# Blocks of a mixture of experts ordered by batch, with the final normalisations of complete batches placed between the last blocks

## What was changed

- The 26 later blocks are ordered by the first batch that has a row in them, so batch b is complete for any data after 4(b+1)+7 blocks. A prefix sum over 4 x 8 segments replaces that over 8 experts, in `later_blocks` and `later_experts`.
- The shared branch's rows stay in SBUF after their gelu (they were stored and loaded again). GpSimd's DMA adds the two expert rows of each pair onto them (`add_rows`), in place of the sums on TensorE.
- Normalisations of batches 0 to 6 are placed between blocks 29 and 38 and behind them; x1 of every batch is stored into `out`, and the normalised rows of batches 0 to 6 are added there by a DMA (`add_out`). Batch 7 is done last, with x added on VectorE.
- The sums are twice the reference's: the pairs' weights are doubled, the shared branch isn't halved, and the inner normalisation's epsilon is four times as large.
- In `split`, the high part of the hidden values is made by ScalarE instead of VectorE. The block's expert is read once on each engine.

```diff
+TAIL_GROUPS = ((0, 5), (5, 7), (7, 8))
...
+        ub = [X[:, b * T:(b + 1) * T, :] for b in range(RING)]
+        ub += [b2b[:, k * T * D:(k + 1) * T * D].rearrange("p (t d) -> p t d", d=D) for k in range(2)]
+        ub += [zone[:, E * D + k * T * D:E * D + (k + 1) * T * D].rearrange("p (t d) -> p t d", d=D) for k in range(2)]
+        last_y = [stage[:, k * T * D:(k + 1) * T * D].rearrange("p (t d) -> p t d", d=D) for k in range(2)]
+        last_x = stage[:, 2 * T * D:3 * T * D].rearrange("p (t d) -> p t d", d=D)
...
             def store_x1(b):
                 sp.wait_ge(x1_ready, T * (b + 1))
-                sp.dma_start(x1_rows[b], x_rows(b).rearrange("p t d -> p (t d)")).then_inc(x1_stored, 16)
+                sp.dma_start(outrows[b], x_rows(b).rearrange("p t d -> p (t d)")).then_inc(x1_stored, 16)
 
             def step(s):
                 leaving, i, nxt = tokens(s - 1), expert(s), expert(s + 1)
-                if leaving is not None and leaving < RING:
+                if leaving is not None:
...
-            yv = y_rows[0:PAIRS, :].rearrange("(b p t k) d -> b p (t k d)", p=P, t=T, k=2)
+            yv = y_rows[0:PAIRS, :].rearrange("(k b p t) d -> k b p (t d)", k=2, p=P, t=T)
 
             def fetch_u(b):
                 sp.wait_ge(u_stored, 16 * B)
                 sp.wait_ge(gap_ready, B)
...
+                sp.wait_ge(x1_stored, 16 * B)
+                sp.wait_ge(xf_ready, T * B)
+                sp.wait_ge(u_in, 16 * b)
+                if b >= RING + 2:
+                    sp.wait_ge(blocks_ready, 3)
+                sp.dma_start(ub[b].rearrange("p t d -> p (t d)"), ubv[b]).then_inc(u_in, 16)
 
             for j in range(ROWS, NB):
                 if j == EARLY:
...
                 n = j - ROWS - 5
                 if 0 <= n < 2 * B and n % 2 == 0:
                     fetch_u(n // 2)
...
+
+            sp.wait_ge(y_ps, HALVES * NB)
+            sp.dma_start(last_x.rearrange("p t d -> p (t d)"), outrows[B - 1]).then_inc(final_in, 16)
             sp.wait_ge(y_stored[0], 16 * HALVES * ((NB + 1) // 2))
             sp.wait_ge(y_stored[1], 16 * HALVES * (NB // 2))
...
+            for k in range(2):
+                sp.dma_start(last_y[k].rearrange("p t d -> p (t d)"), yv[k, B - 1]).then_inc(final_in, 16)
+            for k in range(2):
+                sp.wait_ge(final_sum, 3 + k)
+                sp.dma_start(out[B - 1].rearrange("(p t) d -> p t d", t=T)[:, 2 * k:2 * k + 2, :],
+                             ub[B - 1][:, 2 * k:2 * k + 2, :]).then_inc(stored, 16)
+            sp.wait_ge(stored, 16 * 2)
+            sp.wait_ge(out_added, 16 * (B - 1))
...
+            g.memset(eps[:, 1:2], 4 * EPS_LN).then_inc(consts_set, 1)
...
+            def keep_places(b):
+                g.wait_ge(placed, PLACES * (b + 1))
+                g.tensor_copy(place_then[:, b - FIRST + 1, :], place_of).then_inc(first_placed, 1)
...
+            def add_rows(b, k):
+                if k == 0:
+                    done = 4 * (b + 1) + E - 1
+                    g.wait_ge(u_gelu, b + 1)
+                    g.wait_ge(y_stored[0], 16 * HALVES * ((done + 1) // 2))
+                    g.wait_ge(y_stored[1], 16 * HALVES * (done // 2))
+                else:
+                    g.wait_ge(tail_in[b], 16)
+                g.dma_start(ub[b].rearrange("p t d -> p (t d)"), yv[k, b], accum_op=ALU.add).then_inc(tail_in[b], 16)
+
+            def add_beta(b):
+                g.wait_ge(tail_gamma, b + 1)
+                g.tensor_tensor(ub[b], ub[b], lngb[:, 1, :].unsqueeze(1).broadcast_to([P, T, D]), ALU.add).then_inc(tail_beta, 1)
+
+            def add_out(b):
+                g.wait_ge(last_normed, T * (b + 1))
+                g.wait_ge(x1_stored, 16 * B)
+                g.dma_start(outrows[b], ub[b].rearrange("p t d -> p (t d)"), accum_op=ALU.add).then_inc(out_added, 16)
+
             for j in range(NB):
                 scatter(j)
                 if j + 4 < NB:
                     gather(j + 4)
...
+                if j == 26:
+                    for b in range(5):
+                        add_rows(b, 0)
+                if j == 27:
+                    g.wait_ge(tail_rows_in, 16 * 2)
+                    for b in range(5):
+                        add_rows(b, 1)
+                if j in (30, 34):
+                    add_rows(5 + (j - 30) // 4, 0)
+                if j in (31, 35):
+                    add_rows(5 + (j - 31) // 4, 1)
+                if j in (34, 35):
+                    add_beta(2 * (j - 34))
+                    add_beta(2 * (j - 34) + 1)
+                if j == 36:
+                    add_beta(4)
+            add_beta(5)
+            add_beta(6)
+            for b in range(B - 1):
+                add_out(b)
...
+            mine = {}
+
+            def fetch_expert(j):
+
+                if j == EARLY:
+                    pe.wait_ge(blocks_ready, 3)
+                mine[j] = pe.value_load(ej_i[0:1, j:j + 1], min_val=0, max_val=E - 1)
+
             def up(j, lo, hi):
 
...
+                e = mine[j]
...
                 if j + 1 < NB:
                     turn(j + 1)
                 down(j - 1, 0)
+                if j + 1 < NB:
+                    fetch_expert(j + 1)
                 down(j - 1, 1)
             down(NB - 1, 0)
...
                     for r in range(2):
                         a.activation(h32[:, m % 2, r * BT:(r + 1) * BT], PS[m][:, r * BT:(r + 1) * BT], ACT.Gelu,
                                      bias=b1T[:, bass.ds(e * NH + 2 * m + r, 1)], scale=tab[:, 0, bass.ds(e, 1)]).then_inc(h_act, 1)
+                    if m == 0 and j >= 2:
+                        a.wait_ge(y_ps, HALVES * (j - 1))
+                    a.wait_ge(h_act, NH * j + 2 * m + 2)
+                    a.activation(hhl[:, j % 2, 2 * m:2 * m + 2, 0, :], h32[:, m % 2, :].rearrange("p (r n) -> p r n", r=2), ACT.Copy,
+                                 scale=tab[:, 1, bass.ds(e, 1)]).then_inc(h_high, 1)
 
             def gelu_shared(b):
...
+                a.wait_ge(u_in, 16 * (b + 1))
+                settle(a)
+                a.activation(ub[b], ub[b], ACT.Gelu).then_inc(u_gelu, 1)
+
+            def roots(k, n):
+                lo, hi = TAIL_GROUPS[n]
+                a.wait_ge((tail_mean, last_mean)[k], T * hi)
+                settle(a)
+                a.activation(sdt[k][:, lo * T:hi * T], mvt[k][:, lo * T:hi * T, 1], ACT.Sqrt, bias=eps[:, 1 + k:2 + k]).then_inc((tail_dev, last_dev)[k], 1)
+
+            def inner_norm(b):
+                a.wait_ge(tail_shift, group_of(b) + 1)
+                settle(a)
+                for t in range(T):
+                    at0 = b * T + t
+                    a.activation(ub[b][:, t, :], ub[b][:, t, :], ACT.Identity, bias=shift_i[:, at0:at0 + 1], scale=cft[0][:, at0:at0 + 1]).then_inc(tail_normed, 1)
+
+            def outer_norm(b):
+                a.wait_ge(last_shift, group_of(b) + 1)
+                settle(a)
+                for t in range(T):
+                    at0 = b * T + t
+                    a.activation(ub[b][:, t, :], ub[b][:, t, :], ACT.Identity, bias=shift_o[:, at0:at0 + 1], scale=cft[1][:, at0:at0 + 1]).then_inc(last_normed, 1)
...
+                if j == 31:
+                    a.preload_act_table(ACT.Sqrt)
+                    roots(0, 0)
+                    a.preload_act_table(ACT.Gelu)
+                if j in (33, 34):
+                    inner_norm(2 * (j - 33))
+                    inner_norm(2 * (j - 33) + 1)
+                if j == 35:
+                    inner_norm(4)
             a.preload_act_table(ACT.Sqrt)
...
+            roots(0, 1)
+            roots(1, 0)
+            inner_norm(5)
+            inner_norm(6)
+            for b in range(5):
+                outer_norm(b)
+            roots(1, 1)
+            outer_norm(5)
+            outer_norm(6)
+            roots(0, 2)
+            inner_norm(7)
+            roots(1, 2)
+            outer_norm(7)
...
             def later_blocks():
 
                 link = chain(v, block_steps, 14)
...
+                n = B - FIRST + 1
+                v.wait_ge(first_placed, n)
+                link(v.tensor_tensor(tops[:, 1:n + 1, :], place_then, first_slot.unsqueeze(1).broadcast_to([P, n, E]), ALU.subtract))
...
+                link(v.tensor_tensor(lens, tops[:, 1:n + 1, :], tops[:, 0:n, :], ALU.subtract))
+                link(v.tensor_tensor_scan(ends, ones_by, lens.rearrange("p c e -> p (c e)"), 0.0, ALU.mult, ALU.add))
...
+                link(v.tensor_tensor(passed_by, later_of(), ends.unsqueeze(1).broadcast_to([P, LATER, SEGS]), ALU.is_ge))
+                link(v.tensor_tensor(passed_by, passed_by, leap.unsqueeze(1).broadcast_to([P, LATER, SEGS]), ALU.mult))
                 link(v.tensor_reduce(over[:, 0:LATER], passed_by, AX.X, ALU.add))
...
+                link(v.tensor_scalar(over[:, 0:LATER], over[:, 0:LATER], base[:, 0:1], None, ALU.add))
```

(156 more changed lines are left out.)

194 lines of the change are left out of this document (43 added, 151 removed).

## The computation

```python
probs = jax.nn.softmax(flat @ gate_W, axis=-1)
topk_w, topk_idx = jax.lax.top_k(probs, TOP_K)          # TOP_K = 2
...
out = 0.5 * jax.nn.gelu(flat @ shared_W + shared_b, approximate=False)
for e in range(n_exp):                                   # 8
    h = jax.nn.gelu(flat @ W1[e] + b1[e], approximate=False)
    out = out + combine[:, e:e + 1] * (h @ W2[e] + b2[e])
out = (out - mean) * jax.lax.rsqrt(var + LN_EPS) * gamma + beta
...
x = x + _layernorm(_L0_ffn_ref(_layernorm(x), ...), axis=-1)
```

## The kernel as it stood

| what | value |
|---|---|
| median of 3 runs | 840.3 us (840.11 to 841.27) |
| the profiled execution | 843.13 us, its span 841.4 us |
| busy in the span: PE, DVE, ACT, POOL | 86%, 63%, 44%, 37% |
| chain that ended last: PE, DVE, issue | 67%, 17%, 8% |
| last matmul of the last block ends | 756.7 us |
| last block's rows stored | 762.6 us |
| from 350 to 400 us: PE busy | 40.14 of 50.00 us |
| PE waits from 420 to 755 us | 6.7 us on issue at L461, 1.4 us at L462, 0.3 us on DVE at L461 |
| one bn_stats of 256 columns in the tail, DVE L1740 | 411 ns |
| load of the first batch's y rows in the tail | 4.95 us |

### Its profile

One profiled execution on the slowest core, in us unless ns is written; L12 is line 12 of the kernel. 1 busy time (PEld: TensorE's weight loads), 2 busy tenths in 40 slices (PEclk: granted clock), 3 DMA queues, 4 the chain that ended last, 5 costly groups with the idle time before them and its releaser, 6 DMA issues.

```text
span 841.4 us, 18629 instructions
## 1 busy us (share of the span) xinstructions
PE 725.5 (86%) x5479; PEld 584.9 (70%) x5479; DVE 528.2 (63%) x1392; ACT 366.7 (44%) x669; POOL 314.0 (37%) x380
## 2 busy tenths in 40 slices
PE   4889998989886998969799999999999999995950
PEld 3767787778665877747588887888888788882420
DVE  4478788778673846525465565655566565641894
ACT  2547677666751525214143333333333233320564
POOL 3000544564554122546433233333333233210475
PEclk9789899988977999979799999999999999996995
DMA  7255445623432321111223232232222124107712
GB/s 230 81 193 176 130 148 151 176 77 88 140 111 80 108 71 32 46 52 33 74 86 102 89 102 91 75 94 72 77 74 92 41 52 102 39 20 298 295 75 100
DMA packets 47468, 87.82 MB, mean 104 GB/s; under 512 B 18001, under 2 KB 31634, under 8 KB 45970
## 3 DMA queue, kind: packets, MB, share of 16 engines
q1 hardware_dynamic: 37842, 66.04, 24.0%
q0 software_dynamic: 9536, 20.59, 8.4%
HBM read 54.73 MB, written 31.88 MB: 103 GB/s over the span
## 4 chain that ended last, share of the span: by engine, by line
PE 67%; DVE 17%; issue 8%; ACT 3%; DMA 3%; another core or an unknown queue 1%; POOL 0%; POOLq 0%; DVEq 0%; ACTq 0%; SPq 0%
PE banks L461 18%; PE banks L462 17%; PE banks L463 16%; DVE st L1366 3%; PE banks L842 3%; PE banks L942 2%; PE banks L831 2%; PE banks L850 2%; DVE X L1437 2%; PE banks L1079 1%; PE banks L867 1%; DVE st L1740 1%; PE banks L800 1%; PE banks L834 1%; DVE W L1754 1%
## 5 line engine op out<-in xcount | busy, mean ns | idle before, releaser
L1293 ACT ACTIVATE X<-banks,b1T,tab 128x256 f32<-128x256 f32 x312 | 158.9, 560 | 292.6 <-PE banks L463 177.3
L730 POOL DMA_INDIRECT y_rows<-X,tb x78 | 78.8, 1010 | 285.8 <-DVE X L1690 270.6
L461 PE MATMUL banks<-W,stage 128*128 x624 | 172.3, 276 | 12.9 <-issue 12.4
L461 PE MATMUL banks<-X,W 128*128 128x256 f16 x624 | 172.4, 276 | 8.9 <-DVE X L1676 7.7
L462 PE MATMUL banks<-W,stage 128*128 x624 | 172.4, 276 | 7.6 <-issue 6.7
L463 PE MATMUL banks<-W,stage 128*128 x624 | 172.1, 276 | 4.5 <-issue 4.0
L462 PE MATMUL banks<-X,W 128*128 128x256 f16 x624 | 172.0, 276 | 0.0
L463 PE MATMUL banks<-X,W 128*128 128x256 f16 x624 | 171.8, 275 | 0.0
L1667 DVE TENSOR_SCALAR stage<-X,tab 128x512 f16<-128x512 f32 x156 | 81.2, 520 | 133.0 <-ACT X L1293 127.6
L1669 DVE SCALAR_TENSOR_TENSOR stage<-X,tab,stage 128x512 f16<-128x512 f32 x156 | 118.0, 757 | 5.6
L709 POOL DMA_INDIRECT table<-pay,slot_i x64 | 69.8, 1091 | 58.1 <-PE banks L867 29.3
(11 more groups left out here) (247 smaller groups left out, 1155.0 us busy)
## 6 DMA issues: line engine op xcount, KB each, us to landing
stage<-in_L_ffn_W SPq DMA_DIRECT2D x16, 1024.0 KB
u_rows<-b2b SPq DMA_DIRECT2D x16, 512.0 KB, 3.5
W<-y_rows SPq DMA_DIRECT2D x8, 1024.0 KB, 16.0
X<-in_L_attn_x SPq DMA_DIRECT2D x8, 512.0 KB
xf_rows<-zone SPq DMA_DIRECT2D x8, 512.0 KB, 2.8
b2b<-u_rows SPq DMA_DIRECT2D x8, 512.0 KB, 4.0
W<-u_rows SPq DMA_DIRECT2D x8, 512.0 KB, 11.3
out<-W SPq DMA_DIRECT2D x8, 512.0 KB, 2.6
```

What stands on the lines that cost most here:

```text
L461: pe.matmul(o, lh, rh, start=first, stop=False)
L730: g.indirect_dma_start(out=y_rows, out_offset=bass.IndirectOffsetOnAxis(ap=tb[:, j % ROWS, h, 1:2], axis=0), in_=y32[:, j % 2 * HALVES + h ...
L1293: a.activation(h32[:, m % 2, r * BT:(r + 1) * BT], PS[m][:, r * BT:(r + 1) * BT], ACT.Gelu, bias=b1T[:, bass.ds(e * NH + 2 * m + r, 1)], s ...
```

## Timing with the edit

Change in run time: -4.0%.

The changed kernel takes 806.2 us in the median (802.72 to 810.12, 4 runs) against 840.2 us (838.05 to 841.27), a ratio of 0.960 with a 95% interval of 0.9549 to 0.965: faster by 34 us. The profiled execution took 804.92 us, its span is 803.2 us (841.4 us before).

A forecast was written before the change was run, and what follows sets the result against it. TensorE was taken to bound the kernel in the expert loop. From 840.3 us, minus 43 (tail), plus 6 (statistics, gammas), plus 3 (adding DMAs), minus 3 (reads), plus 1 (block choice) gave 804 us, 8 times in 10 between 791 and 824.

The forecast's parts named there:

- main mechanism: Behind the last block, where nothing overlapped for 85 us, only batch 7 and what is left of 0 to 6 remain.
- The tail: From the last result to the end: 85 us before, ending near 798 us after, so about 43 us given back.
- the storing of the last output: At the very end: takes 8.5 us, read from 832.86 us to the end of the kernel before, giving 798 us.
- near 790: Behind the last block: time in us at which batch 7's last addition ends, before its output is stored.
- ScalarE's 28 passes: Behind ScalarE's last block: normalising passes of 0.6 us, 17 us ahead of the second roots, leaving ScalarE free at 771 us.
- The loop was priced to lose 7 us in all: Expert loop: 6 us and 3 us lost, about 3 us saved by fewer expert reads, 1 us lost choosing blocks.
- Statistics and gammas between the blocks, 6 us: Blocks 29 to 38: they add 4 to 7 us to a VectorE block; priced at 6 us lost.
- adding DMAs, 3 us: Blocks 26 and 27: ten adding DMAs of 512 KB share GpSimd's queue with gather, costing 3 us.
- TensorE would wait now and then: Blocks 29 to 38: longer VectorE blocks make TensorE wait occasionally; priced within 6 us.
- The high part on ScalarE "fits": Expert loop: at 0.8 us per 512 columns, ScalarE is busy about 9 of a block's 11 us, so it fits.
- Fewer reads of the expert, 3 us gained: Expert loop: reading the block's expert fewer times saves about 3 us.
- The longer choice of the later blocks, 1 us lost: Choosing the later blocks takes longer and costs 1 us.

## Afterwards

### Why the prediction was right, and where its steps were off

The prediction was 804 us, from 791 to 824; 806.2 us was measured. Its main mechanism held. That the number came so close is partly luck: the loop lost 5 us more than priced and the tail gave back 7 us more, and the two cancelled.

**The main cause is the overlap of the closing work with the expert loop.** Blocks ordered by batch let batches 0 to 6 be closed between the last blocks. With the same kernel and only this closing work (adding DMAs, statistics, norms, gamma, beta) put behind the last block, it took 853.1 us, 47 us more than the 806.2 us of the changed kernel. In the order tried, the tail without TensorE's sums and without GpSimd's additions of x was no gain in itself.

**The tail was priced to give back 43 us; it gave 50.5.** From the last result to the end it took 84.7 us and now takes 34.1. Forecast were 41 us (756.75 to 798). Two terms of the sum make up nearly all of the difference.

The first is the storing of the last output, priced at 8.5 us by what lay between 832.86 us and the end in the kernel before. That stretch was misread: it holds ScalarE's last norm and GpSimd's addition of x, which ended at 838.35 us, so the store itself had 3.0 us:

```profile
833.86 2.07 ACT L1347 ACTIVATE W<-W,c,cf 128x256 f32<-128x256 f32 x4 [2.06 <-DVE c L1765]
836.01 2.34 POOL L774 TENSOR_TENSOR W<-W,X 128x1024 f32<-128x1024 f32 x1 [3.15 <-ACT W L1347]
```

In the changed kernel it took 4.7 us, from the end of the last addition at 798.5 us to 803.2. The second is a slip of addition: ScalarE free at 771 us, two additions (2.5), statistics (2), norm (2.4) and 9 us for the rest come to 787 us and not "near 790".

Counted from the start of the last result, those steps should have ended 30.1 us behind it, and they ended 29.5 us behind. Here too errors cancelled. ScalarE's 28 passes took 0.50 us each and not 0.6 (sixteen of them in a row 7.96 us). But it first waited 5.0 us for VectorE's statistics of batch 6, and eight more passes, of batches 5 and 6 (4.0 us), stood ahead of batch 7; the prediction counted neither. So ScalarE was free 18.3 us behind the last result's start and not 14.3. In return VectorE's additions and statistics of batch 7 ran beside these passes and not behind them, and batch 7's norm ended 21.3 us behind the last result's start where 21.1 us were forecast.

**The loop was priced to lose 7 us in all; it lost 12.3** (the last result starts at 769.06 us and not at 756.75): 0.9 us gained up to block 9, 4.4 us gained from there to block 26, 17.5 us lost behind. By parts:

- *Statistics and gammas between the blocks, 6 us, and adding DMAs, 3 us.* The closing work cost the loop 19.7 us: from block 26 to 38 it took 151.3 us, and 131.6 us with that work behind the loop. Most of it goes by one path, of which the prediction said only that TensorE would wait now and then. VectorE works in order, and what is put behind `result` delays the next copy of turned rows for TensorE. TensorE waited 13.3 us for this copy in those blocks, and not at all with the closing work behind the loop. How much of it is the adding DMAs' is not settled. With the statistics, roots and factors a block later VectorE's 3.7 us of waits for them were gone and blocks 29 to 31 took 4.3 us less, but the later blocks took 5.3 us more, in part because ScalarE's norms now waited for the factors, and the whole took 804.1 us (ratios 0.959 and 0.960). Behind the longest of these waits, 4.75 us, TensorE also ran slower for a while: its matmuls start 0.21 us apart until 662.5 us, with a granted clock of 0.50 from 660 to 662 us, the lower of its two levels (1.2 GHz), and 0.11 us apart after that. From 640 to 670 us the granted clock was 0.94, and 1.00 in the kernel before:

```profile
659.79 0.39 PE L463 MATMUL banks<-X,W 128*128 128x256 f16 x1 [4.75 <-DVE X L1735]
659.97 0.42 PE L464 MATMUL banks<-X,W 128*128 128x256 f16 x1
...
662.32 0.42 PE L463 MATMUL banks<-X,W 128*128 128x256 f16 x1
662.53 0.35 PE L464 MATMUL banks<-X,W 128*128 128x256 f16 x1
662.72 0.27 PE L465 MATMUL banks<-X,W 128*128 128x256 f16 x1
662.83 0.27 PE L463 MATMUL banks<-X,W 128*128 128x256 f16 x1
```

- *A cost that the prediction hadn't at all: GpSimd's beta locks VectorE out.* Two low parts took 6.90 us in place of 1.4 beside two GpSimd additions (5.09 us), one gamma 6.61 us in place of 1.2 beside two others (5.03 us), and two low parts 2.76 us in place of 1.4 beside a single one (2.36 us). With beta of five batches on VectorE the kernel took 800.0 us, 6 us less, although VectorE had 6.2 us more to do; the intervals of the two ratios overlap, but blocks 26 to 38 took 147.1 us against 151.3. The Trainium skill, in "SBUF — State Buffer", section "Who interferes with whom", says that a VectorE instruction with two SBUF inputs contends with a GpSimd instruction that reads SBUF, and that the loser is blocked for the whole instruction. The trace agrees: both kinds of victim have two SBUF inputs, and GpSimd's additions kept about their usual 2.4 us each. VectorE was held for both of GpSimd's additions in a row. The gamma's record starts 0.49 us ahead of GpSimd's (738.02 and 738.51 us), so the trace doesn't show that GpSimd was first. In the tail before, the same additions ran mostly beside statistics, which have one input and kept their 1.4 us for a batch. The Trainium skill, in "GPSIMD Engine Reference", section "4.1 Engine selection", puts an elementwise operation of two inputs at about twice VectorE's time on GpSimd. GpSimd's addition of 2347 ns and VectorE's product of the same shape of 1242 ns in the tail before agree.

- *The high part on ScalarE "fits".* By busy time it did: 0.72 us each against the 0.8 us estimated, and ScalarE 63 of 100 us busy. (The forecast of about 9 us in a block was a slip, as eight gelus of 0.56 us and four high parts of 0.8 us make 7.7; about 7.2 us were measured.) By latency it did not fit. The last quarter's gelu, high part and low part follow one another, now on two engines, VectorE's copy of the next block's rows stood behind that low part, and TensorE's next `up` started 0.15 us after the copy. With the high part back on VectorE the kernel took 795.1 us; with it on ScalarE and the copy moved ahead of the last quarter 788.5 us, and then TensorE was busy for 100.00 of 100 us. So the change as it stands leaves about 18 us that the order of two calls gives, more than twice the loss that the prediction put on the loop.

- *Fewer reads of the expert, 3 us gained.* From block 9 to 26 the changed kernel was 4.4 us faster than the one before. With three reads on TensorE put back it took 1.2 to 2.4 us more in these 17 blocks than four kernels with one read, and the interval of its time overlaps with the changed kernel's. So the size may be about right for the whole loop, but it isn't shown.

- *The longer choice of the later blocks, 1 us lost.* No cost shows: block 9, in which it stands, took 14.1 us for 12.2, but block 8 took 19.5 for 21.6, and the result of block 9 started 0.9 us earlier than before.

What stays open: the idle time ahead of the last quarter's gelu, up to 2.7 us, is ended by something that the trace calls remote; what it is was not found. Nor was it split how much of the 19.7 us is statistics and how much adding DMAs, gammas and norms.

### What to carry to other kernels

Work that each part of the data closes on its own can be put under a loop that another engine bounds, if the order of the loop completes the parts early; here that took 69 us off the end for 20 us in the loop. Before adding to an in-order engine, find the one instruction in its queue that the bounding engine waits for, and keep it ahead of everything that waits for others: busy shares of 43 and 63% hid a limit that a swap of two calls took away. And keep GpSimd's elementwise work on SBUF away from stretches in which VectorE reads two SBUF inputs.

### What the runs showed of the hardware

- A VectorE instruction held by GpSimd was shown as one long instruction and not as idle time: a gamma of 6.61 us for 1.2 us of work raises VectorE's busy share, and the waits of VectorE say nothing of it.
- DMAs that add to their target moved about half of what plain ones did. The adds into `out` ran mostly at 200 to 225 GB/s from about 783 us on with the 16 engines busy throughout, where the plain loads of batch 7 just ahead of them (with the first adds beside them) reached 419 GB/s. The two go in opposite directions, but the fourteen adds from DRAM into SBUF behind the loop were as slow: 7.3 MB in 37.7 us, 195 GB/s. The first of these two lines is the mean busy share, in tenths, of 40 slices from 777 to 804 us:

```profile
DMA  5999590049999999999999999999999999972000
GB/s 200 364 358 419 212 97 0 18 97 200 200 219 219 200 225 200 200 218 218 200 225 200 200 219 225 218 200 200 200 231 212 218 206 222 343 294 88 0 0 0
```

- TensorE was shown 98.48% busy from 500 to 600 us and yet did 4% fewer matmuls than it did at best. A matmul is shown 0.27 us long while the next one starts 0.11 us after it, so a start that comes up to 0.16 us late leaves no gap in the busy time. The number of matmuls in the window tells it: 875 in the kernel before, 911 in the changed one, 948 with the copy moved.
